# A retention-and-MoE block on one NeuronCore: the ends of the retention reordered on four engines, and one sigmoid moved in the first MoE

## The chip, the cores and the metric

The kernel runs on one core of a Trainium2 chip. The metric is the device time of one execution in microseconds (us); three executions of the kernel before took 453.77, 454.10 and 454.12 us, median 454.1 us. The engines are named as in the profile: PE (TensorE, matrix products), PEld (its weight loads), DVE (VectorE), ACT (ScalarE), POOL (GpSimd), SP (SyncE, which issues most DMAs). Each engine works through its own instruction list in order and waits on semaphores for the others.

## The reference

The input x holds 1024 tokens of width 256 (two sequences of 512). Three stages follow one another, each added to x:

```python
x = x + 0.5 * ffn(layernorm(x))        # first MoE
x = x + attn(layernorm(x))             # retention, then an MLP inside it
x = x + 0.5 * ffn(layernorm(x))        # second MoE, same weights
```

`ffn` is a mixture of experts: a sigmoid router picks 8 of 16 experts per token, normalises their weights (times 2.5), and every expert computes `(silu(h Wg) * (h Wu)) Wd`; two shared slabs of the same form are added without weights. The kernel computes all 16 experts for all tokens and multiplies by the router weight, which is 0 for those not picked. `attn` is a retention layer: q, k, v and a gate from a normalised x, q and k rotated, scores masked causally with a decay, 16 heads of width 16, a root-mean-square norm per head, silu gate, output projection, residual; then root-mean-square norm, an MLP 256 -> 1024 -> 256 with GELU, and a residual again.

## The kernel before

**Tiles and stages.** Tokens lie in T = 8 tiles of 128 partitions; tiles 0 to 3 are half 0, tiles 4 to 7 half 1. Every matrix product of float32 is done as three products of a high and a low part (`three`, L500, L502, L504). So whatever feeds PE is made twice: a "head" by ACT (a Copy with rounding) and a "rest" by DVE or POOL (the source minus the head). PSUM has 8 banks of 512 columns (`ps`); banks 4 to 7 (`ACC` = 4) hold accumulators in the MoE and MLP and scores in the retention.

The time runs as follows: first MoE to about 168 us, retention to about 236 us, MLP to about 292 us, second MoE to the end. The loops of both MoEs go over pairs of slabs ("units": slab, half). The order on every engine is written out by hand, one function per engine and stage; there is no scheduler. An instruction that waits holds all that stands behind it on its engine.

**First MoE, its first two slabs.** `slabs` calls, on every engine, unit (0, half 0), `between(1)`, unit (1, half 0), `between(2)`, unit (0, half 1), `between(3)`, unit (1, half 1), `between(4)`. A unit on PE is `gate_up` (two groups of six products); on ACT it is a Silu, a weight conversion (`head_down` or `head_gate_up`) and the head of the hidden state (`hT_hi`, L1054), which waits for DVE's `hid`; on DVE `hid` and its rest. Between the units runs the router: PE makes the logits of half 1 in `between(2)` right behind `gate_up` of unit (1, half 0); ACT's `probabilities(m, 1)` makes the sigmoid of them (L1062); PE transposes the probabilities in `between(3)` (L685), together with the router weights of half 0 (L693); ACT copies these to `combT` (`keep_weights`, L1079), writes them to HBM with a DMA of its own queue, from where SP loads them broadcast (`bc`) for the routed experts; the first `down` product (L500 in `between(4)`) waits for that copy too, as its bank is the same.

**Retention.** It loops over tiles s = 0 to 7 on every engine, with stages skewed: at step s, tile s gets rotated heads, scores and masks; tile s - 1 its own part, state part and numerators; tile s - 2 its norm and gate; tile s - 3 its output projection. The functions that matter are:

- PE: `heads_transposed` (L809, needs POOL's `qkp`), `state_product` (L841), `project` (q and k, or v and gate, of the next tile), `scores` (L825), `own_transposed` (L856), `numerators` (L866, L872; needs DVE's `o_n` of the tile before), `out_transposed` (L883, needs the gated output `o_g` and ACT's `keep_v` of a later tile), `out_project`, and `transpose_tokens` (L532), which turns normalised tokens for the next product.
- DVE: `rest_of_output` (L1483, `aT_lo`), `under_root` (L1523 to L1526, `f_in`, from ACT's squares L1200), `keep_state`, `add_state`, `add_output` (L1489, `z`), `rotate` (L1476, L1477), four `mask_scores` (L1495, `att`), `scale_heads` (L1532, `o_n`, needs POOL's `f`), `statistics` (L1240, L1243), `normalise` (L1253, `y`), `rest_of_tokens` (L1265, `yT_lo`).
- POOL: `inverse_rms` (L1715, `f`: a power on 128 x 16 values), `add_rotated` (L1708, `qkp`), `gate_output` (L1721, `o_g`), `residual_base` (L1700, the base of `z`), `inverse_root` (L1604 to L1607, `rms` of half 0 ahead of the MLP, "stage 2").

At s = 1, tokens of half 1 are transposed and split for the projections; PE waits for their rest ahead of the product for v and gate of tile 2 (`ylo_done` 8). At s = 7, half 0 is normalised for the MLP: mean squares (`statistics` at the end of s = 6), `inverse_root` on POOL, `normalise` on DVE, `transpose_tokens` on PE into banks 4 and 5 (after the masks of tile 7 have read these banks), head and rest, then `up(0)`, the first product of the MLP. The MLP's function on each engine interleaves the last tiles' ends with its own units: on PE `up(0)`, `out_project(5)`, `up(1)`, `numerators(7)`; on DVE `rest_of_tokens`, `under_root(6)`, and so on; on POOL `inverse_rms(6)`, the weight rests (`gu_lo`, `d_lo`), `inverse_rms(7)`.

Of the kernel before, what the change touches and what calls it, by code (L numbers as in the profile page):

```python
# [57 lines left out]
def build(nc, a):  # L58
    ctx = ExitStack()
    with ctx:  # L60
# [436 lines left out]
        def _(pe):  # L497
# [388 lines left out]
            def out_project(t):  # L886
# [3 lines left out]
                                 k == 0, k == KD - 1)  # L890
                last.then_inc(proj_done, 1)

            def retention():


                transpose_tokens(1, 0)
                down(MOE - 2, 0, 1, "moe0")
                project(0, "qk")
                down(MOE - 1, 1, 1, "moe0")
                project(0, "vg")  # L900
                for s in range(T):
                    heads_transposed(s)
                    state_product(s)
                    if s == 1:
                        transpose_tokens(1, 1, banks=(3, 1))
                    if s >= 3:
                        out_project(s - 3)
                    if s < T - 1:
                        project(s + 1, "qk")
                    scores(s)  # L910
                    if s >= 1:
                        own_transposed(s - 1)
                    if s == 1:
                        pe.wait_ge(ylo_done, 8)
                    if s < T - 1:
                        project(s + 1, "vg")
                    elif s == T - 1:
                        pe.wait_ge(att_done, NB * (T - 1) + KD)
                        transpose_tokens(2, 0)
                    if s >= 1:  # L920
                        numerators(s - 1)
                    if s >= 2:
                        out_transposed(s - 2)
                own_transposed(T - 1)

# [15 lines left out]
        def _(act):  # L941
# [45 lines left out]
            def slab_part(part, between):  # L987
# [32 lines left out]
                def unit(n, j, h, place):  # L1020
                    if part == "moe1" and place == "last" and (j, h) == (1, 1):
                        last_unit()
                        return
                    q, u = unit_of(n, j, h, part), up_unit_of(n, j, h, part)
                    if place == "early" and (h, n - n0) == (0, 3):
                        probabilities(m, 1)
                    act.wait_ge(g_done, u + 1)
                    if old(n) or h == 1:
                        act.wait_ge(hid_done, u - 1)
                    nc.scalar.activation(sg[:, j], ps[:, j, :], ACT.Silu).then_inc(act_done, 1)  # L1030

                    if place == "early":
                        early_unit(n - n0, n, j, h, q, u)
                        return
                    if place == "late":
                        if h == 0 and n < LATE + 2:
                            head_gate_up(n + 2, j, part)
                        elif h == 1 and n < LATE + 2:
                            head_gate_up(n + 4, j, "fc")
                        if h == 0:  # L1040
                            head_down(n, j, part)
                        elif n == MOE - 1:
                            act.wait_ge(vec_in, 16 * 4)
                            head_of_tokens(1, 0, retn_w)
                    elif h == 0:
                        head_down(n, j, part)
                    elif place != "last":
                        head_gate_up(n + 2, j, part)
                    elif n + 2 < LAST:
                        head_gate_up(n + 2, j, part_of(n + 2))  # L1050
                    act.wait_ge(hid_done, u + 1)
                    if old(n):
                        act.wait_ge(down_done, q - 3)
                    nc.scalar.activation(hT_hi[:, j, hidden_slot(n, j, h, part)], hid[:, j], ACT.Copy).then_inc(hhi_done, 1)  # L1054
# [28 lines left out]
            def moe(part):  # L1083
                m = PART[part][2]
                if m == 0:
                    head_of_tokens(3 * m, 0)
                    probabilities(m, 0)

                def between(i):
                    if i == 1:  # L1090
                        keep_probabilities(m, 0)
                        head_of_tokens(3 * m, 1)
                    elif i == 2:
                        probabilities(m, 1)
                    elif i == 3:
                        keep_weights(m, 0)
                        keep_probabilities(m, 1)
                    else:
                        attention_weights()
                        keep_weights(m, 1)  # L1100

                slab_part(part, between if m == 0 else None)
# [100 lines left out]
            def retention():  # L1203
                keep_v(0)
                for s in range(T):
# [9 lines left out]
                    if s < T - 1:  # L1215
                        keep_v(s + 1)
                    else:
                        head_of_tokens(2, 0, final_w)
                    if s >= 1:
                        squares(s - 1)  # L1220

# [13 lines left out]
        def _(dve):  # L1235
# [179 lines left out]
                nc.vector.tensor_tensor(o_g[:], o_n[:], sgate[:, t % KEEP, :], ALU.mult).then_inc(og_done, 1)  # L1415

            def mlp():
                rest_of_tokens(2, 0, final_w)
                under_root(T - 2)
                rest_of_output(T - 3)  # L1420
                add_output(T - 3)
# [114 lines left out]
            def retention():  # L1536
                rotate(0)
                moe_residual("moe0", [2, 3])
                statistics(1, x, of_half(1), after_pairs(0))
                for s in range(T):  # L1540
                    if s >= 3:
                        rest_of_output(s - 3)
                    if s >= 2:
                        under_root(s - 2)
                    if s % NCH < NCH - 1:
                        keep_state(s)
                        add_state(s)
                    if s >= 3:
                        add_output(s - 3)
                    if s + 1 < T:  # L1550
                        rotate(s + 1)
                    if s == 1:
                        rest_of_tokens(1, 1, retn_w, (3, 1))
                    elif s == T - 1:
                        normalise(2, of_half(0), z, rms, False)
                    if s == 0:
                        normalise(1, of_half(1), x, rms, True)
                    mask_scores(s, 0)
                    mask_scores(s, 1)
                    if s >= 2:  # L1560
                        scale_heads(s - 2)
                    mask_scores(s, 2)
                    mask_scores(s, 3)
                    if s == T - 2:
                        statistics(2, z, of_half(0), added)


            nc.vector.memset(cos_t[:, 0, :], 0.0).then_inc(warm_set, 1)
# [19 lines left out]
        def _(pool):  # L1588
# [88 lines left out]
            def mlp():  # L1677
                inverse_rms(T - 2)
                for u in range(MLP):
                    if u < MLP - 2:  # L1680
                        rest_gate_up(MOE + u + 2, u % 2, "fc")
                    if u == 1:
                        inverse_rms(T - 1)
                    elif u >= 2:
                        rest_down(MOE + u, u % 2)
# [37 lines left out]
            def retention():  # L1723
                add_rotated(0)
                inverse_root(1, of_half(1), "twice")
                for s in range(T):
# [3 lines left out]
                        add_rotated(s + 1)  # L1730
                    if s >= 2:
                        gate_output(s - 2)
                    residual_base(s)
                    if s in (2, 3):
                        rest_down(MOE + s - 2, s - 2)
                    elif s == T - 2:
                        inverse_root(2, of_half(0), "rms")

# [76 lines left out]
```

## Time and profile before

| what | value |
|---|---|
| three runs, median | 454.1 us (453.77 to 454.12) |
| the profiled execution's own time | 453.78 us |
| its span, first to last instruction | 451.7 us |
| mean granted clock of PE | 1.000 |
| PE busy | 440.2 us (97%) |
| PEld busy | 372.0 us (82%) |
| DVE busy | 282.2 us (62%) |
| ACT busy | 209.9 us (46%) |
| POOL busy | 176.0 us (39%) |
| chain that ended last: PE | 83% of the span |

All times below are from the start of the span in one profiled execution; its own time is 2.08 us more than the span. A row of the timeline gives start, duration, engine, line, operation, `out<-in`, shape, and in brackets how long the engine had been idle before and what ended that ("issue" means that the profile shows no releaser). Records of PE overlap, as products are pipelined, so the distance between starts tells more than the durations.

### The profile page before, as it was taken

How to read it: one execution, taken by the hardware profiler on the slowest of the kernel's cores; microseconds unless marked ns; L12 is line 12 of the kernel's file. 1: busy time of each engine (PE TensorE's matmuls, PEld its weight loads, DVE VectorE, ACT ScalarE, POOL GpSimd, SP SyncE). 2: the span in 40 equal slices, each digit the busy share in tenths (PEclk: the TensorE clock that was granted, in tenths of full speed). 3: DMA queues.
4: the chain of work that ended last, by engine and by line, in shares of the span. 5: the costliest groups of instructions: out<-in, count | busy, mean ns of one | idle time of the engine just before them, and what ended most of it. 6: DMA issues, size and time to landing. Idle time of an engine off the chain costs nothing.

```text
span 451.7 us, 8524 instructions
## 1 busy us (share of the span) xinstructions
PE 440.2 (97%) x2818; PEld 372.0 (82%) x2818; DVE 282.2 (62%) x534; ACT 209.9 (46%) x389; POOL 176.0 (39%) x173
## 2 busy tenths in 40 slices
PE   8999999999999999999989999999999999999997
PEld 3778888888888887678768997878888888888886
DVE  5745755555555488977786677585554555555546
ACT  4574343343354433444357676765434434434432
POOL 5225622122134225487878776550212212212210
PEclk9999999999999999999999999999999999999999
DMA  8414443345635020000001232340334335334202
GB/s 264 115 52 148 122 122 104 101 119 168 225 118 128 25 70 3 1 0 2 1 2 48 72 111 87 111 128 14 119 98 134 94 96 135 94 94 137 95 22 94
DMA packets 46667, 41.49 MB, mean 92 GB/s; under 512 B 4320, under 2 KB 37360, under 8 KB 46640
## 3 DMA queue, kind: packets, MB, share of 16 engines
q1 hardware_dynamic: 46336, 40.92, 30.5%
q8 instruction: 16, 0.26, 0.2%
q10 hardware_dynamic: 304, 0.21, 0.2%
q14 instruction: 11, 0.09, 0.1%
HBM read 39.94 MB, written 1.18 MB: 91 GB/s over the span
## 4 chain that ended last, share of the span: by engine, by line
PE 83%; DVE 9%; POOL 3%; issue 2%; ACT 2%; DMA 1%; POOLq 0%; DVEq 0%; ACTq 0%
PE ps L500 26%; PE ps L504 26%; PE ps L502 26%; DVE y L1250 2%; POOL f L1715 1%; DVE att L1495 1%; DVE stats L1240 1%; PE ps L825 1%; PE ps L856 1%; DVE hid L1335 1%; PE ps L532 1%; DVE yT_lo L1263 1%; DMA x<-in_x 1%; POOL rstd L1615 1%; DVE yT_lo L1265 1%
## 5 line engine op out<-in xcount | busy, mean ns | idle before, releaser
L500 PE MATMUL ps<-yT_hi,gu_hi 128*128 128x512 f32 (+1 forms) x292 | 115.8, 396 | 0.0
L504 PE MATMUL ps<-yT_lo,gu_hi 128*128 128x512 f32 (+1 forms) x292 | 114.8, 393 | 0.0
L502 PE MATMUL ps<-yT_hi,gu_lo 128*128 128x512 f32 (+1 forms) x292 | 114.8, 393 | 0.0
L1348 DVE TENSOR_TENSOR hT_lo<-hid,hT_hi 128x512 fp32r<-128x512 f32 x71 | 64.5, 908 | 69.3 <-ACT hT_hi L1054 64.4
L500 PE MATMUL ps<-d_hi,hT_hi 128*128 128x256 f32 x320 | 91.0, 284 | 0.4 <-issue 0.4
L502 PE MATMUL ps<-d_hi,hT_lo 128*128 128x256 f32 x320 | 90.5, 283 | 0.0
L504 PE MATMUL ps<-d_lo,hT_hi 128*128 128x256 f32 x320 | 90.4, 283 | 0.0
L1637 POOL TENSOR_TENSOR d_lo<-raw_d,d_hi 128x256 fp32r<-128x256 f32 x48 | 39.5, 822 | 113.9 <-ACT d_hi L971 113.8
L1629 POOL TENSOR_TENSOR gu_lo<-raw_gu,gu_hi 128x512 fp32r<-128x512 f32 x32 | 42.0, 1314 | 90.1 <-ACT gu_hi L965 88.2
L1331 DVE TENSOR_TENSOR sw<-sg,bc 128x512 f32<-128x512 f32 x63 | 45.7, 725 | 43.5 <-ACT sg L1030 43.5
L1030 ACT ACTIVATE sg<-ps 128x512 f32<-128x512 f32 x71 | 42.3, 596 | 55.8 <-PE ps L504 54.9
L504 PEld LDWEIGHTS ps<-yT_lo,gu_hi 128*128 128x128 f32 x292 | 55.1, 189 | 12.4
L500 PEld LDWEIGHTS ps<-d_hi,hT_hi 128*128 128x128 f32 x320 | 60.9, 190 | 4.1 <-issue 0.8
L502 PEld LDWEIGHTS ps<-d_hi,hT_lo 128*128 128x128 f32 x320 | 61.1, 191 | 3.0
L500 PEld LDWEIGHTS ps<-yT_hi,gu_hi 128*128 128x128 f32 x292 | 55.3, 189 | 9.7 <-issue 0.2
L502 PEld LDWEIGHTS ps<-yT_hi,gu_lo 128*128 128x128 f32 x292 | 55.4, 190 | 9.1
L504 PEld LDWEIGHTS ps<-d_lo,hT_hi 128*128 128x128 f32 x320 | 61.1, 191 | 0.0
L1054 ACT ACTIVATE hT_hi<-hid 128x512 fp32r<-128x512 f32 x63 | 39.4, 626 | 25.0 <-DVE hid L1335 24.3
L1335 DVE TENSOR_TENSOR hid<-sw,ps 128x512 f32<-128x512 f32 x63 | 43.3, 687 | 5.8 <-PE ps L504 0.5
L971 ACT ACTIVATE d_hi<-raw_d 128x256 fp32r<-128x256 f32 x48 | 20.0, 416 | 56.9 <-PE ps L504 56.0
L965 ACT ACTIVATE gu_hi<-raw_gu 128x512 fp32r<-128x512 f32 x32 | 20.2, 630 | 20.5 <-PE ps L504 20.2
L1715 POOL TENSOR_TENSOR f<-f_in,nhalf 128x16 f32<-128x16 f32 x8 | 23.3, 2917 | 9.7 <-DVE f_in L1526 9.7
(158 smaller groups left out, 604.4 us busy)
## 6 DMA issues: line engine op xcount, KB each, us to landing
bc<-comb_T SPq DMA_DIRECT2D x64, 256.0 KB, 3.5
raw_gu<-in_Wg SPq DMA_DIRECT2D x32, 128.0 KB, 3.0
raw_gu<-in_Wu SPq DMA_DIRECT2D x32, 128.0 KB, 2.9
raw_d<-in_Wd SPq DMA_DIRECT2D x32, 128.0 KB, 2.1
raw_gu<-in_fc_w SPq DMA_DIRECT2D x16, 128.0 KB, 2.3
raw_d<-in_fc_w SPq DMA_DIRECT2D x16, 128.0 KB, 2.3
x<-in_x SPq DMA_DIRECT2D x4, 256.0 KB, 3.7
cos_t<-in_cos_t SPq DMA_DIRECT2D x4, 256.0 KB, 4.2
```

The source lines that it names most:

```text
L500: nc.tensor.matmul(dst, w_hi, m_hi, start=start, stop=False, skip_group_check=True)
L502: nc.tensor.matmul(dst, w_lo, m_hi, start=False, stop=False, skip_group_check=True)
L504: last = nc.tensor.matmul(dst, w_hi, m_lo, start=False, stop=stop, skip_group_check=True)
L965: nc.scalar.activation(gate_up_of(n, j)[0], raw_gu[:, j], ACT.Copy).then_inc(guhi_done, 1)
L1030: nc.scalar.activation(sg[:, j], ps[:, j, :], ACT.Silu).then_inc(act_done, 1)
L1054: nc.scalar.activation(hT_hi[:, j, hidden_slot(n, j, h, part)], hid[:, j], ACT.Copy).then_inc(hhi_done, 1)
L1331: nc.vector.tensor_tensor(sw[:, j], sg[:, j], bc[:, j, h, :], ALU.mult).then_inc(sw_done, 1)
L1335: nc.vector.tensor_tensor(hid[:, j], weighted[:, j], ps[:, 2 + j, :], ALU.mult).then_inc(hid_done, 1)
L1348: nc.vector.tensor_tensor(hT_lo[:, j, slot], hid[:, j], hT_hi[:, j, slot].bitcast(F32), ALU.subtract).then_inc(hlo_done, 1)
L1629: nc.gpsimd.tensor_tensor(lo.rearrange("p m c i -> p (m c i)"), raw_gu[:, j].rearrange("p m c i -> p (m c i)"), hi.rearrange("p m c i -> p ...
L1637: nc.gpsimd.tensor_tensor(lo, raw_d[:, j], hi.bitcast(F32), ALU.subtract).then_inc(dlo_done, 1)
L1715: nc.gpsimd.tensor_tensor(f[:], f_in[:], nhalf[:], ALU.pow).then_inc(f_done, 1)
```

## The change

On PE, `last_tile` takes the place of the body of step 7: the own part of tile 6 and the output projection of tile 4 come before the scores, and the tokens of half 0 are transposed into bank 0 (first 128 features) and bank 4 (second), of which only the second waits for a mask (of block 0). `out_transposed(3)` moves from the end of step 5 to behind `heads_transposed(6)`. On DVE at s = 1, `rest_of_tokens` moves ahead of `rotate`; the statistics of tiles 0 to 2 move to the end of step 5 and those of tile 3 to behind `add_output(3)` in step 6; in step 7 `under_root(5)` comes first, `normalise` ahead of `add_output`, and `scale_heads(5)` behind the first mask instead of the second. On POOL, `inverse_root` of half 0 takes the place of `residual_base(6)` in step 6; that one moves to step 7, and `residual_base(7)` into the MLP ahead of `inverse_rms(7)`. On ACT in the first MoE, the sigmoid of half 1 moves ahead of the head of the hidden state of unit (1, half 0). No instruction is added or removed.

```diff
 PE
+            def last_tile(s):
+                own_transposed(s - 1)
+                out_project(s - 3)
+                scores(s)
+                for k, bank in enumerate((0, ACC)):
+                    if k == 1:
+                        pe.wait_ge(att_done, NB * s + 1)
+                    for t in range(TH):
+                        pe.wait_ge(y_done, 2 * T + t + 1)
+                        last = nc.tensor.transpose(ps[:, bank, t * P:(t + 1) * P], y[:, t, k * P:(k + 1) * P], ident[:])
+                    last.then_inc(yT_done, 1)
+                numerators(s - 1)
+                out_transposed(s - 2)
                 for s in range(T):
                     heads_transposed(s)
+                    if s == NCH + 2:
+                        out_transposed(s - 3)
                     state_product(s)
+                    if s == T - 1:
+                        last_tile(s)
+                        break
...
-                    elif s == T - 1:
-                        pe.wait_ge(att_done, NB * (T - 1) + KD)
-                        transpose_tokens(2, 0)
                     if s >= 1:
                         numerators(s - 1)
-                    if s >= 2:
+                    if s >= 2 and s != NCH + 1:
                         out_transposed(s - 2)
 ACT
+                    if place == "first" and (j, h) == (1, 0):
+                        head_down(n, j, part)
+                        probabilities(m, 1)
+                        act.wait_ge(hid_done, u + 1)
+                        nc.scalar.activation(hT_hi[:, j, h], hid[:, j], ACT.Copy).then_inc(hhi_done, 1)
+                        return
...
-                    elif i == 2:
-                        probabilities(m, 1)
...
-                        head_of_tokens(2, 0, final_w)
+                        head_of_tokens(2, 0, final_w, (0, ACC))
 DVE
-                rest_of_tokens(2, 0, final_w)
+                rest_of_tokens(2, 0, final_w, (0, ACC))
...
                 for s in range(T):
+                    if s == T - 1:
+                        under_root(s - 2)
                     if s >= 3:
                         rest_of_output(s - 3)
-                    if s >= 2:
+                    if 2 <= s < T - 1:
                         under_root(s - 2)
                     if s % NCH < NCH - 1:
                         keep_state(s)
                         add_state(s)
+                    if s == T - 1:
+                        normalise(2, of_half(0), z, rms, False)
                     if s >= 3:
                         add_output(s - 3)
+                    if s == T - 2:
+                        statistics(2, z, [TH - 1], added)
+                    if s == 1:
+                        rest_of_tokens(1, 1, retn_w, (3, 1))
                     if s + 1 < T:
                         rotate(s + 1)
-                    if s == 1:
-                        rest_of_tokens(1, 1, retn_w, (3, 1))
-                    elif s == T - 1:
-                        normalise(2, of_half(0), z, rms, False)
                     if s == 0:
                         normalise(1, of_half(1), x, rms, True)
                     mask_scores(s, 0)
-                    mask_scores(s, 1)
+                    if s < T - 1:
+                        mask_scores(s, 1)
                     if s >= 2:
                         scale_heads(s - 2)
+                    if s == T - 1:
+                        mask_scores(s, 1)
                     mask_scores(s, 2)
                     mask_scores(s, 3)
-                    if s == T - 2:
-                        statistics(2, z, of_half(0), added)
+                    if s == T - 3:
+                        statistics(2, z, range(TH - 1), added)
 POOL
                     if u == 1:
+                        residual_base(T - 1)
                         inverse_rms(T - 1)
...
-                    residual_base(s)
+                    if s == T - 1:
+                        residual_base(s - 1)
+                    if s == T - 2:
+                        inverse_root(2, of_half(0), "rms")
+                    elif s < T - 1:
+                        residual_base(s)
                     if s in (2, 3):
                         rest_down(MOE + s - 2, s - 2)
-                    elif s == T - 2:
-                        inverse_root(2, of_half(0), "rms")
```

## Rows read from the trace of the kernel before

**Rows 1.** Windows view: us; busy PE, PEld, DVE, ACT, POOL (instructions); clock, DMA share, GB/s.

```profile
230.00:240.00 10.00, 8.96 (x117) 7.18 (x117) 7.48 (x19) 5.82 (x11) 8.27 (x5) 1.00 0.01 2
```

**Rows 2.** Timeline of PE, first MoE: start, duration, line, operation, tiles, [idle before <-releaser].

```profile
19.79 0.39 PE L504 MATMUL ps<-yT_lo,gT_hi 128*16 128x512 f32 x1
...
23.67 0.41 PE L685 MATMUL ps<-ident,probT 16*128 16x16 f32 x4 [0.30 <-ACT probT L1062]
...
27.49 0.36 PE L500 MATMUL ps<-d_hi,hT_hi 128*128 128x256 f32 x1 [0.44 <-issue]
...
33.01 0.39 PE L504 MATMUL ps<-yT_lo,gu_hi 128*128 128x512 f32 x1
33.24 0.60 PE L693 MATMUL ps<-ident,comb 128*16 128x128 f32 x4
```

**Rows 3.** Timeline of ACT, first MoE.

```profile
9.47 1.28 ACT L1062 ACT_TABLE_LOAD   x1
...
11.43 0.59 ACT L1062 ACTIVATE probT<-ps 16x512 f32<-16x512 f32 x1 [0.67 <-PE ps L504]
...
21.09 0.63 ACT L1054 ACTIVATE hT_hi<-hid 128x512 fp32r<-128x512 f32 x1 [2.73 <-DVE hid L1335]
...
23.03 0.59 ACT L1062 ACTIVATE probT<-ps 16x512 f32<-16x512 f32 x1
...
24.93 0.60 ACT L1030 ACTIVATE sg<-ps 128x512 f32<-128x512 f32 x1
...
26.82 0.57 ACT L1079 ACTIVATE combT<-ps 16x512 f32<-16x512 f32 x1
```

**Rows 4.** Timeline of PE, retention and start of the MLP.

```profile
185.59 0.50 PE L500 MATMUL ps<-vg_hi,yT_hi 128*128 128x512 f32 x1 [0.95 <-DVE yT_lo L1265]
...
187.52 0.60 PE L809 MATMUL ps<-ident,qkp 128*128 128x128 f32 x4
...
229.26 0.39 PE L500 MATMUL ps<-o_hi,aT_hi 128*128 128x256 f32 x1 [0.68 <-DVE aT_lo L1483]
...
233.40 1.09 PE L532 MATMUL ps<-ident,y 128*128 128x128 f32 x8 [1.04 <-DVE att L1495]
...
241.05 0.63 PE L866 MATMUL ps<-ident,oT 128*128 128x128 f32 x4 [0.58 <-DVE o_n L1532]
```

**Rows 5.** Timeline of DVE, retention and start of the MLP.

```profile
182.94 0.68 DVE L1476 TENSOR_TENSOR rot_c<-ps,cos_t 128x512 f32<-128x512 f32 x1
...
184.14 1.40 DVE L1265 SCALAR_TENSOR_TENSOR yT_lo<-ps,retn_w,yT_hi 128x512 fp32r<-128x512 f32 x2
...
220.40 0.43 DVE L1483 TENSOR_TENSOR aT_lo<-ps,aT_hi 128x256 fp32r<-128x256 f32 x1 [1.29 <-ACT aT_hi L1193]
...
227.23 1.39 DVE L1240 BATCH_NORM_STATS2 stats<-z 128x6 f32<-128x256 f32 x4
...
231.01 1.14 DVE L1253 TENSOR_SCALAR y<-z,rms 128x256 f32<-128x256 f32 x4 [0.32 <-POOL rms L1607]
...
233.88 0.42 DVE L1532 TENSOR_TENSOR o_n<-ps,f 128x256 f32<-128x256 f32 x1 [0.54 <-POOL f L1715]
...
235.42 1.40 DVE L1265 SCALAR_TENSOR_TENSOR yT_lo<-ps,final_w,yT_hi 128x512 fp32r<-128x512 f32 x2
```

**Rows 6.** Timeline of POOL, retention and start of the MLP.

```profile
184.30 1.27 POOL L1708 TENSOR_TENSOR qkp<-rot_c,rot_s 128x512 f32<-128x512 f32 x1 [3.96 <-DVE rot_s L1477]
...
228.98 0.20 POOL L1604 TENSOR_TENSOR pw<-mv 128x4 f32<-128x4 f32 x1 [0.84 <-DVE mv L1243]
...
230.95 2.90 POOL L1715 TENSOR_TENSOR f<-f_in,nhalf 128x16 f32<-128x16 f32 x1
...
235.10 1.22 POOL L1700 TENSOR_SCALAR z<-x,mv,rstd 128x256 f32<-128x256 f32 x1
...
237.52 2.92 POOL L1715 TENSOR_TENSOR f<-f_in,nhalf 128x16 f32<-128x16 f32 x1 [1.19 <-DVE f_in L1526]
```

**Rows 7.** Timeline of ACT, tile 7 of the retention.

```profile
227.88 0.40 ACT L1200 ACTIVATE sq<-ps 128x272 f32<-128x272 f32 x1 [0.24 <-PE ps L872]
```

More of the change, by code:

```diff
@@ L907, in retention @@
                         out_project(s - 3)
-                    if s < T - 1:
-                        project(s + 1, "qk")
+                    project(s + 1, "qk")
                     scores(s)
@@ L914, in retention @@
                         pe.wait_ge(ylo_done, 8)
-                    if s < T - 1:
-                        project(s + 1, "vg")
-                    elif s == T - 1:
-                        pe.wait_ge(att_done, NB * (T - 1) + KD)
-                        transpose_tokens(2, 0)
+                    project(s + 1, "vg")
                     if s >= 1:
                         numerators(s - 1)
-                    if s >= 2:
+                    if s >= 2 and s != NCH + 1:
                         out_transposed(s - 2)
@@ L1097, in between @@
                         keep_probabilities(m, 1)
-                    else:
+                    elif i == 4:
                         attention_weights()
```

## The prediction

> **What bounds the kernel now.** I read the totals first (PE busy 97% of the span), then PE's waits, then the timeline of each engine around every wait. PE sets the time: in the loops of both MoEs it never idles, so work saved on another engine there is worth nothing, and a change can win only where PE waits. Outside the loops PE stands still in a few places, and the edits sit at several of them. In the first MoE PE idles 0.30 us for ACT's sigmoid and 0.44 us ahead of the first `down` product [rows 2]. The profile names no releaser for the second, but ACT's `combT` ends at 26.82 + 0.57 = 27.39 [rows 3], 0.10 before PE goes on. In the retention PE idles 0.95 us at step 1 for DVE's `yT_lo`, 0.68 for `aT_lo`, 1.04 for a mask in step 7, and in the MLP's start 0.58 for `o_n` [rows 4]. All these follow from an order: what PE needs stands behind something else on DVE, ACT or POOL.
>
> **The change, part by part.**
>
> *Sigmoid.* Now ACT waits 2.73 us for DVE's `hid` ahead of the head at 21.09, and only then come table load, sigmoid (23.03 to 23.62), load again and Silu at 24.93 [rows 3]. So the hole runs from 18.36 to 21.09. The load does not wait for what its activation waits for: the first one ran at 9.47, ended at 10.75, and its sigmoid began at 11.43 after 0.67 of idling [rows 3]. After the change the load runs 18.36 to 19.64. The logits' last product ends at 19.79 + 0.39 = 20.18 [rows 2], and with the 0.04 that an answer takes (`f` ends at 230.95 + 2.90 = 233.85, `o_n` begins at 233.88, [rows 5, 6]) the sigmoid goes 20.22 to 20.81, before 21.09. The head is not delayed, with 0.28 to spare. Behind it (21.72) stands only Silu's load, so Silu begins near 23.03 instead of 24.93: 1.90 earlier. `combT`, which follows at a fixed distance, then ends near 25.5. PE loses both stalls. A product of 0.39 is followed by the next one 0.23 later, so 0.16 of its record overlaps [rows 2]; a stall costs its idle time plus that overlap: 0.30 + 0.16 and 0.44 + 0.16, together 1.06. `combT`'s DMA goes out 1.9 earlier too, ahead of PE's 1.06, so the broadcast loads behind it on SP come no later relative to PE, and the second half's routing on DVE likewise. Bounds: 0.74 (idle alone) to 1.2.
>
> At this point the Trainium skill speaks against the change: ScalarE: Activation LUTs, section What ACT_TABLE_LOAD costs, counts a drain of about 1.38 us beside the load of 1.28, some 2.66 us for every switch. The trace shows the load with 1.28, but its sigmoid at 23.03 and the Silu at 24.93 leave only 1.31 for load and gaps [rows 3]. By the page as an added hold, an estimate, this part would save nothing and the sum would be 1.06 smaller.
>
> *Step 1.* `rest_of_tokens` now stands behind two rotation products: 182.94 to 184.14 is 1.20 [rows 5]. Ahead of them it goes 182.94 to 184.34, and PE's v-and-gate product of tile 2 can follow the own part directly, 0.95 + 0.16 at most earlier. But the rotation now ends 1.32 later (two starts of 0.66), so POOL's `qkp`, which waited for it, moves from 184.30 to 185.62 and ends at 186.89 [rows 6]. PE's `heads_transposed(2)`, now at 187.52 [rows 4], would be ready at 186.5 and has to wait for `qkp` until 186.95: 0.57 gained, 0.4 or more turned into a new wait. The tile's later steps hang on these heads, so 0.57 it is. Bounds: 0.4 (a slower addition on POOL) to 1.0.
>
> *Step 5 and 6.* `out_transposed(3)` and the heads of tile 6 change places. The former waits for ACT's copy of the gate, and ACT's head of its result and `aT_lo` at 220.40 follow it; the heads fill that wait, but the output projection still waits for `aT_lo`. I count 0; without that cover it could cost the few tenths of the transposes. The statistics of three tiles fit into DVE's 1.29 idle before `aT_lo` [rows 5]: four began at 227.23, and the `aT_lo` behind them (0.43 long) ended by 229.26 [rows 4, 5], so they hold DVE for 1.60 at most, and three for about 1.2. That of tile 3 falls into the wait for the next projection. If they did not fit, `aT_lo` and with it PE would be late by the excess.
>
> *Step 7, the largest part.* The `rms` of half 0 waited on POOL for statistics at 228.98, and its power (0.84 idle before, [rows 6]) stood in front of `inverse_rms(5)`, which began at 230.95 and took 2.90. That held `scale_heads(5)` to 233.88, with two masks behind it, then `yT_lo` at 235.42 [rows 5], `inverse_rms(6)` at 237.52 [rows 6], and PE's `numerators(7)` at 241.05 [rows 4]. POOL had been free since 228.98 - 0.84 = 228.14, and 1.22 before that lay the base of tile 6. In its place the power's steps, 230.95 - 228.98 = 1.97, run from 226.92 to 228.89. `under_root(5)` comes first on DVE: squares end at 228.28 [rows 7]. From the end of the two `yT_lo` (235.42 + 1.32 = 236.74) to 237.52 the same operations take 0.78 now, so `inverse_rms(5)` begins at 228.28 + 0.04 + 0.78 = 229.10 and ends at 232.00. `o_n` follows at 232.03. From `o_n` to `yT_lo` two masks stood, 1.54 in all, so 0.34 + 2 x 0.60. Now three stand there, 2.14: `yT_lo` at 234.17, 1.25 earlier. `under_root(6)`, `inverse_rms(6)`, `o_n` of tile 6 and `numerators(7)` keep their distances: 1.25 earlier.
>
> PE must keep up. The heads of tile 7 end at 229.26 - 0.68 = 228.58. The own part, about a third of the three groups ahead of the transposes, fills the stall for `aT_lo`, which ends near 229.4 (0.43 behind `under_root`). These groups took 229.26 to 232.36 [rows 4], so 3.10; from 228.58 they last until 231.68. `y` (1.14 for four tiles, [rows 5]) is done by 230.6. The first four transposes no longer wait for a mask. The second four wait for the mask of block 0, which ends between 231.9 and 232.3; only in the later case does that mask hold `o_n` up, by some 0.25. `up(0)` then waits for `yT_lo`, not for a mask. Bounds of this part: 1.0 to 1.4.
>
> *Moved bases.* Each `residual_base` takes 1.22 on POOL [rows 6]. That of tile 6 now stands where that of tile 7 did, before the 1.19 that POOL waits for `inverse_rms(6)`. That of tile 7 goes in front of `inverse_rms(7)`, where POOL waits for DVE in any case. Cost 0; uncovered, up to 1.22 on the last tile, of which PE would feel part.
>
> **The sum.** 1.06 + 0.57 + 0 + 1.25 = 2.88 us. All are waits of PE upstream of work that is bound by PE, so they should reach the end. The profiled execution took 453.78 us, 2.08 more than its span and 0.32 below the median of 454.1. The sum gives 450.9 from the one and 451.2 from the other; I say 451.0.
>
> **The rivals.**
>
> *POOL or DVE holds the end of the retention.* The power of half 0 ends at 228.89 and `inverse_rms(5)` needs POOL at 229.10: 0.2 of slack, and every tenth beyond is PE's. For it: POOL is busy 8.27 of 10 us there [rows 1], and the base of tile 7 moves beside DVE's work. Against: nothing there grows longer. Half or none of 1.25 is left: a gain of 1.6 to 2.3, 451.7 to 452.4.
>
> *A table switch holds ACT for longer than its load.* Twice 1.28 would bring the sigmoid to 20.92 and its end to 21.51, the head to 22.14 and Silu to 24.71; `combT` comes only 0.22 earlier, and so the sum loses 0.84: about 451.9. The rows of ACT speak against it [rows 3]; the page named above speaks for it.
>
> *The change doesn't do what it says.* The waits come back elsewhere: the head of `hid` behind a late sigmoid, `qkp`, `y`, and the new order yields under 0.9. For it: at step 1 four tenths already do. Then 453.3 to 454.9.
>
> *Slower: the clock of PE.* A pause of about 1.0 us is left before `numerators(7)` and it now stands in a stretch with more waits on either side. The granted clock is 1.00, so 2.4 GHz, in the stretch with the 1.04 pause [rows 1], which speaks against a fall. If it fell to 1.2 GHz, each us of product work would take one more: beyond 2.9 us of such work the gain is used up, beyond 3.8 it is slower, and 5 us of it give 456.
>
> **How the numbers follow.** The forecast has 0.66; its own range is 450.2 to 451.8 (parts at their bounds sum to 2.1 and 3.6). The held end of the retention has 0.14, the table switch 0.06, no effect 0.08, the clock 0.06. A range of 450.2 to 452.4 takes in the forecast and the first two rivals and leaves out 0.14 and some of the edges. 0.2% (0.9 us) is about what can be told from no change here. Faster by more: 0.66 + 0.14 + 0.06 = 0.86; within: 0.08; slower: 0.06.
>
> **What would show it.** In the first MoE: the sigmoid before the head at 21.1, Silu near 23.0, no PE idle before L685 and the first `down`, and the retention beginning 1.1 earlier. At step 1: no wait for `yT_lo`, a new one of about 0.4 for `qkp`. At the end: `inverse_rms(5)` directly behind the power of half 0, `scale_heads(5)` 1.85 earlier and `yT_lo` 1.25 earlier in that frame, PE's pause before `numerators(7)` about 1.0. The prediction is wrong if a gain is there at the end of a stage but not at the end of the span, or if POOL's power or `qkp` delays more than said.

## The result and the profile after

The changed kernel took 451.73 us (median of four runs, 451.42 to 451.92), the kernel before 454.11 in the same runs: 2.38 us less, a ratio of 0.9949 with a 95% interval of 0.9937 to 0.9961. The forecast was 451.0, inside a range of its own of 450.2 to 451.8, so the change is faster as said. The gain is 0.5 us smaller than the sum of 2.88. The profiled execution was the slowest of the four, 451.92 us, with a span of 449.8.

The view of PE's waits, of after, in us in total, number and longest: the masks of tile 7 (1.04, [rows 4]), the sigmoid, the unnamed pause ahead of `down` [rows 2] and the `yT_lo` of step 1 are no longer among the large ones.

```profile
PE ps L500 <- DVE aT_lo L1503: 1.0, 2, 0.5
PE ps L866 <- DVE o_n L1552: 0.8, 1, 0.8
...
PE ps L809 <- POOL qkp L1736: 0.5, 2, 0.3
PE ps L500 <- ACT qkT L1191: 0.2, 1, 0.2
PE ps L904 <- DVE att L1515: 0.2, 1, 0.2
```

Lines have moved: 1046 is the Silu, 1084 the sigmoid, 904 the transposes of `last_tile`, 1429 DVE's rest of the hidden state, 1435 the gate of the last tiles, 1503 `aT_lo`, 1552 `o_n`, 1728 `residual_base`, 1743 `inverse_rms`.

Where the time went is best read off starts of PE's instructions that both kernels have. The table gives their shift against before, in us, less the shift of the first logits product, which lies ahead of every edit (between 0.06 and 0.48 us there, and it differs from run to run). It also holds the experiments.

| kernel | retention begins (L809, tile 0) | step 3 | `numerators(7)` | `out_transposed(7)` | last product | median |
|---|---|---|---|---|---|---|
| after | -1.02 | -1.52 | -2.63 | -2.36 | -2.09 | 451.73 |
| e1 sigmoid alone | -1.06 | -1.05 | -1.04 | -1.02 | -1.09 | 452.83 |
| e2 step 1 alone | 0.01 | -0.51 | -0.49 | -0.48 | -0.49 | 453.42 |
| e3 end alone | 0.01 | 0.02 | -1.10 | -0.85 | -0.87 | 453.12 |
| e4 base back | -1.04 | -1.57 | -2.65 | -2.65 | -2.45 | 451.25 |
| e5 `out_transposed(3)` back | -1.02 | -1.53 | -2.62 | -2.36 | -2.35 | 451.65 |
| e6 base behind `f` | -1.07 | -1.57 | -2.67 | -2.70 | -0.44 | 452.53 |
| e7 state behind rotation | -1.05 | -1.92 | -3.01 | -3.00 | -2.76 | 451.09 |
| e8 rests split | -1.08 | -1.61 | -2.79 | -2.80 | -2.78 | 451.29 |
| e9 scores first | -1.02 | -1.49 | -2.46 | -2.47 | -2.40 | 451.37 |
| e10 e8, statistics later | -1.04 | -1.53 | -3.24 | -3.13 | -2.54 | 451.34 |
| e11 e7, e8, e9 | -1.07 | -1.89 | -2.76 | -2.75 | -2.85 | 451.32 |
| e12 e11, statistics later | -1.06 | -1.91 | -2.87 | -2.90 | -2.45 | 451.32 |

So of after the first MoE gave 1.02, step 1 0.50, the retention's end 1.11, and 0.27 was given back between `numerators(7)` and `out_transposed(7)`. The last 0.27 (-2.36 to -2.09) was lost at the start of the second MoE, in these rows of ACT and PE of after:

```profile
290.63 0.42 ACT L987 ACTIVATE late_d_hi<-raw_d 128x256 fp32r<-128x256 f32 x1 [1.82 <-DMA raw_d<-in_sWd]
...
298.11 1.47 PE L532 MATMUL ps<-ident,y 128*128 128x128 f32 x8
```

ACT's wait for a weight transfer (`raw_d`) holds Silu behind it, DVE's `hid` and `y` behind that, and the eight transposes of `y` on PE then take 1.47. In after, e4 and e7 this wait is 1.80 to 1.82 and the transposes take 1.46 or 1.47; in the other eleven traces the wait is 1.41 to 1.59 and they take 1.25 to 1.36. So the last column of after, e4 and e7 holds 0.26 to 0.31 that came back there. These three executions also took longer than the median of their kernels. One execution of each kernel was profiled, and none shows what made the transfer late, so whether an edit has a part in it stays open.

First MoE, timeline of ACT, of after (start, duration, engine, line, operation, tiles, idle time before and what ended it):

```profile
18.61 1.28 ACT L1084 ACT_TABLE_LOAD   x1
20.45 0.59 ACT L1084 ACTIVATE probT<-ps 16x512 f32<-16x512 f32 x1 [0.56 <-PE ps L504]
21.33 0.63 ACT L1055 ACTIVATE hT_hi<-hid 128x512 fp32r<-128x512 f32 x1 [0.29 <-DVE hid L1355]
21.98 1.28 ACT L1046 ACT_TABLE_LOAD   x1
23.27 0.60 ACT L1046 ACTIVATE sg<-ps 128x512 f32<-128x512 f32 x1
...
25.16 0.57 ACT L1101 ACTIVATE combT<-ps 16x512 f32<-16x512 f32 x1
```

The load lies in the hole that was there [rows 3], the sigmoid is over at 21.04, and the head still waits for DVE's `hid`, 0.29 more. Silu starts 1.66 earlier than before in this clock and `combT` as much; this clock runs 0.22 later, so it is 1.88 against the logits. PE, same kernel, has neither of its two pauses [rows 2]:

```profile
23.53 0.42 PE L685 MATMUL ps<-ident,probT 16*128 16x16 f32 x4
...
26.75 0.28 PE L500 MATMUL ps<-d_hi,hT_hi 128*128 128x256 f32 x1
```

Retention and MLP, timeline of PE, of after:

```profile
186.17 0.66 PE L809 MATMUL ps<-ident,qkp 128*128 128x128 f32 x4 [0.29 <-POOL qkp L1736]
...
187.51 0.50 PE L500 MATMUL ps<-qk_hi,yT_hi 128*128 128x512 f32 x1 [0.22 <-ACT qkT L1191]
...
219.59 0.39 PE L500 MATMUL ps<-o_hi,aT_hi 128*128 128x256 f32 x1 [0.47 <-DVE aT_lo L1503]
...
238.64 0.63 PE L866 MATMUL ps<-ident,oT 128*128 128x128 f32 x4 [0.85 <-DVE o_n L1552]
```

The wait of 0.95 for `yT_lo` [rows 4] became 0.29 for `qkp` and 0.22 for what hangs on it. The pause ahead of `numerators(7)` is longer than before (0.85 against 0.58, [rows 4]) and yet it ends 1.11 earlier by this stage: PE comes to it sooner than `o_n` does.

### The profile page after: what moved, and what is told of

The parts are those of the page before. It is cut to its first block, busy times and chain, and to the rows that moved or that the text cites. A ratio compares the mean times of both kernels' runs of the same rounds, so it can differ in the third digit from the quotient of the medians.

```text
span 449.8 us, 8524 instructions
## 1 busy us (share of the span) xinstructions
PE 441.0 (98%) x2818; PEld 372.1 (83%) x2818; DVE 283.6 (63%) x534; ACT 209.9 (47%) x389; POOL 175.9 (39%) x173
## 4 chain that ended last, share of the span: by engine, by line
PE 87%; DVE 7%; POOL 2%; issue 2%; ACT 2%; DMA 1%; DVEq 0%; ACTq 0%; POOLq 0%; SPq 0%
PE ps L500 27%; PE ps L504 26%; PE ps L502 26%; DVE y L1270 2%; PE ps L825 1%; PE ps L856 1%; PE ps L510 1%; PE ps L532 1%; DVE att L1515 1%; POOL f L1743 1%; PE ps L866 1%; DVE yT_lo L1285 1%; PE ps L809 1%; DMA raw_d<-in_sWd 1%; PE ps L872 1%
```

## The experiments

**Do the parts add?** e1, e2 and e3 each put one part of the change's diff into the kernel before: its part on ACT in the first MoE; `rest_of_tokens` of step 1; everything from step 5 on (the rest of the diff, unchanged).

```diff
 e1
+                    if place == "first" and (j, h) == (1, 0):
+                        head_down(n, j, part)
+                        probabilities(m, 1)
...
 e2
+                    if s == 1:
+                        rest_of_tokens(1, 1, retn_w, (3, 1))
                     if s + 1 < T:
                         rotate(s + 1)
...
```

> The kernel before with the moved sigmoid alone. Theory (three separate gains that add up; 0.27 us of the last one given back by residual_base(7)): the retention's first heads (L809) 1.03 us earlier relative to the router's first logits, time 1.0 us less, 453.1. Rival (the parts interfere: each alone gives what was forecast, 1.06 + 0.57 + 1.25, and some is lost when they meet): 1.06 less, the same here within what can be told; the sum of the three runs decides.

> The kernel before with rest_of_tokens ahead of the rotation at step 1 alone. Theory: the wait for yT_lo (0.95) goes, a wait for qkp comes, 0.5 us less, 453.6. Rival (parts interfere): 0.57 less.

> The kernel before with the retention's end alone (steps 5 to 7 and the bases; sigmoid and step 1 as before). Theory: 1.12 us earlier at numerators(7), 0.85 at out_transposed(7), time 0.85 less, 453.25. Rival (parts interfere): 1.25 less, 452.85. The sum of e1 to e3 is 2.4 by the theory and 2.9 by the rival.

Medians: 452.83 (ratio 0.9971, 0.9959 to 0.9983), 453.42 (0.9985, 0.9977 to 0.9994) and 453.12 (0.9987, 0.9976 to 0.9998), beside 454.05 of before. By PE's last product the parts give 1.09, 0.49 and 0.87, together 2.45; after had 2.36 behind `out_transposed(7)`. They add. In the table each part moves its own place, and the shift then stays to the end. The medians sum to 1.22 + 0.63 + 0.93 = 2.78, by themselves nearer to the 2.9 of the rival than to the 2.4 of the theory, but each difference has a spread of some tenths. The starts decide.

**What gave back 0.27?** In after, on POOL and then on DVE:

```profile
238.90 0.73 POOL L1652 TENSOR_TENSOR gu_lo<-raw_gu,gu_hi 128x256 fp32r<-128x256 f32 x1 [0.17 <-ACT gu_hi L979]
239.61 2.19 POOL L1728 TENSOR_SCALAR z<-x,mv,rstd 128x256 f32<-128x256 f32 x1
241.78 2.92 POOL L1743 TENSOR_TENSOR f<-f_in,nhalf 128x16 f32<-128x16 f32 x1
...
245.37 0.73 POOL L1664 TENSOR_TENSOR d_lo<-raw_d,d_hi 128x256 fp32r<-128x256 f32 x1
```

```profile
238.94 1.84 DVE L1429 TENSOR_TENSOR hT_lo<-hid,hT_hi 128x512 fp32r<-128x512 f32 x2
...
241.23 0.18 DVE L1546 SCALAR_TENSOR_TENSOR f_in<-ssq,den 128x16 f32<-128x16 f32 x1
...
245.46 0.93 DVE L1435 TENSOR_TENSOR o_g<-o_n,sgate 128x256 f32<-128x256 f32 x1
```

The base of tile 7 took 2.19 instead of 1.22 [rows 6] beside DVE's two rests. So `inverse_rms(7)` began not with its input (241.41) but at 241.78, the weight rests behind it came later, and one of them fell on the gate `o_g`, which took 0.93. e4 moves the base back:

```diff
                     if u == 1:
-                        residual_base(T - 1)
                         inverse_rms(T - 1)
...
                     if s == T - 1:
                         residual_base(s - 1)
+                        residual_base(s)
```

> The changed kernel with residual_base(7) in step 7 again, behind residual_base(6), instead of in the MLP ahead of inverse_rms(7). Theory (the base beside DVE's rests takes 2.19 us, makes POOL late, and its weight rests then slow gate_heads(7) from 0.67 to 0.93): inverse_rms(7) begins right behind f_in, out_transposed(7) 0.27 earlier, time 0.25 less than the changed kernel, 451.45. Rival (that loss comes from DVE's own order and not from the base): no difference, 451.7.

It took 451.25 us (0.9936, 0.9923 to 0.9949), 0.48 below after, of which the starts of PE at `out_transposed(7)` explain 0.29. POOL and DVE of e4:

```profile
232.12 2.44 POOL L1727 TENSOR_SCALAR z<-x,mv,rstd 128x256 f32<-128x256 f32 x2
...
241.50 2.90 POOL L1742 TENSOR_TENSOR f<-f_in,nhalf 128x16 f32<-128x16 f32 x1 [1.85 <-DVE f_in L1546]
...
245.13 0.74 POOL L1664 TENSOR_TENSOR d_lo<-raw_d,d_hi 128x256 fp32r<-128x256 f32 x1
```

```profile
245.47 0.67 DVE L1435 TENSOR_TENSOR o_g<-o_n,sgate 128x256 f32<-128x256 f32 x1
```

Two bases in one place take 2.44, `inverse_rms(7)` begins with its input, `o_g` is over 0.25 sooner, and `out_transposed(7)` keeps the whole gain (-2.65). e6 puts the base behind `inverse_rms(7)` instead:

```diff
                     if u == 1:
-                        residual_base(T - 1)
                         inverse_rms(T - 1)
+                        residual_base(T - 1)
```

> The changed kernel with residual_base(7) behind inverse_rms(7) in the MLP instead of ahead of it. Theory (the loss at out_transposed(7) is the meeting of POOL's weight rests with gate_heads(7)): inverse_rms(7) begins 0.35 earlier, but gate_heads(7) stays slower than 0.67 and out_transposed(7) keeps 0.1 to 0.3 of its delay. Rival (the loss is only that inverse_rms(7) begins late): out_transposed(7) comes 0.27 earlier, as in e4.

At `out_transposed(7)` the rival held (-2.70), as `o_g` took only 0.42. With e4 this ties the 0.27 to the place of the base. But the kernel took 452.53 (0.9974, 0.9957 to 0.9992), and neither outcome had that. POOL, DVE, PE and ACT of e6:

```profile
244.40 1.27 POOL L1728 TENSOR_SCALAR z<-x,mv,rstd 128x256 f32<-128x256 f32 x1
...
249.97 0.88 POOL L1634 TENSOR_TENSOR rms<-pw,nhalf 128x3 f32<-128x3 f32 x1
...
250.88 1.84 DVE L1273 TENSOR_SCALAR y<-z,rms 128x256 f32<-128x256 f32 x3 [2.79 <-POOL rms L1634]
...
257.11 0.77 PE L532 MATMUL ps<-ident,y 128*128 128x128 f32 x5 [0.76 <-DVE y L1273]
...
261.08 0.42 ACT L979 ACTIVATE gu_hi<-raw_gu 128x256 fp32r<-128x256 f32 x1 [1.09 <-DMA raw_gu<-in_fc_w]
```

The base lies on POOL ahead of the weight rests and the `rms` of tiles 4 to 6. In e4 that `rms` began at 248.80 and its `y` at 249.71; here all is 1.17 later, and PE waits 0.76 us for the `y` of tile 7. In e4 PE reached these transposes at 255.67, three tiles took 0.49, and `y` of tile 7 was over at 256.00: about 0.1 of slack. This is the next bound, and it comes back below. ACT then waits for a weight transfer, and PE has three waits for `y` between 274 and 276, 1.42 in all, where e4 has one of 0.41; that chain I did not take apart. The profiled execution took 453.66, 1.13 above the median. Behind the transposes at 257.11 the shift is -1.62. This first loss, 1.08, is near what the medians of e4 and e6 differ by (1.28), so the other executions need not have the second.

**Was the move in step 5 worth nothing?** e5 is after with `out_transposed(3)` back at the end of step 5.

```diff
-                    if s == NCH + 2:
-                        out_transposed(s - 3)
...
-                    if s >= 2 and s != NCH + 1:
+                    if s >= 2:
                         out_transposed(s - 2)
```

> The changed kernel with out_transposed(3) at the end of step 5 again. Theory (both orders wait for the same copies of ACT): out_project(3) and numerators(7) at the same place within 0.05 us, time the same. Rival (the moved transposes are worth the 0.36 that PE idled before them): out_project(3) 0.3 later, time 0.3 more.

451.65 us (0.9944, 0.9924 to 0.9964); the shifts are those of after to 0.01 as far as `out_transposed(7)`. PE then pauses 0.36 ahead of `out_transposed(3)` instead of 0.47 ahead of the projection. Worth 0, as forecast.

**What remains at step 1?** e7 is e4 with DVE's `add_state(1)` behind the rotation, so that `qkp` starts sooner.

```diff
-                        add_state(s)
+                        if s != 1:
+                            add_state(s)
...
                     if s + 1 < T:
                         rotate(s + 1)
+                    if s == 1:
+                        add_state(s)
```

> e4 (base of tile 7 back in step 7) with add_state(1) moved behind the rotation at step 1. Theory (what is left at step 1 is the chain add_state, yT_lo, rotation, qkp): qkp 0.36 earlier, the wait of 0.29 ahead of L809 gone, heads of tile 3 (L809) 0.3 to 0.4 earlier than in e4, time 450.9. Rival (the wait is then taken over by ACT's copies of v and gate ahead of state_product): under 0.15 earlier.

451.09 us (0.9926, 0.9908 to 0.9945), the lowest median here. PE of e7 has only the second of the two new waits:

```profile
185.83 0.66 PE L809 MATMUL ps<-ident,qkp 128*128 128x128 f32 x4
...
187.17 0.50 PE L500 MATMUL ps<-qk_hi,yT_hi 128*128 128x512 f32 x1 [0.22 <-ACT qkT L1191]
```

It gains 0.35 at step 3 and keeps it (0.31 at the last product). So 0.35 of what step 1 fell short of its pause was `qkp`, as the forecast had it.

**What remains at the end?** e8 is e4 with `under_root(6)` between DVE's two `yT_lo`. e9 is e4 with `scores(7)` ahead of `out_project(4)` on PE, and two masks ahead of `add_output(4)` and `o_n` on DVE.

```diff
 e8 (DVE, mlp)
-                rest_of_tokens(2, 0, final_w, (0, ACC))
+                rest_of_tokens(2, 0, final_w, (0, ACC), [0])
                 under_root(T - 2)
+                rest_of_tokens(2, 0, final_w, (0, ACC), [1])
 e9 (PE, last_tile; DVE, step 7)
-                out_project(s - 3)
                 scores(s)
+                out_project(s - 3)
...
+                    if s == T - 1:
+                        mask_scores(s, 0)
+                        mask_scores(s, 1)
                     if s >= 3:
                         add_output(s - 3)
...
```

> e4 with under_root(6) between the two halves of yT_lo for the MLP. Theory (numerators(7) hangs on the chain yT_lo, under_root(6), inverse_rms(6), o_n): inverse_rms(6) 0.66 earlier, PE's wait of 0.86 ahead of numerators(7) shrinks, up(0)'s second half 0.4 to 0.5 later, numerators(7) 0.4 to 0.66 earlier, time 450.7. Rival (DVE's statistics of tiles 4 and 5 hold o_n instead of f): 0.1 or less.

> Base: the kernel of e4 (residual_base(7) back in step 7). Edit: in step 7 TensorE issues scores(7) ahead of out_project(4), and VectorE masks the first two groups of scores(7) ahead of add_output(4), with o_n(6) behind them. Theory (what remains at retention's end is that o_n(6) and the masks wait for scores that stand behind a projection that nobody needs soon): the wait of 0.63 us of the first mask on TensorE goes, scores(7) and the end of the masks come 0.7 to 0.9 us sooner, the rests of yT about 0.75 us sooner, the numerators of tile 7 0.5 to 0.75 us sooner than in e4: 450.5 to 450.8 us against 451.25 of e4. Rival (o_n(6) now stands behind two masks, so the transposed copy of tile 6, the numerators and the squares of tile 6 come no sooner, and f(7) still sets the end): under 0.2 us against e4, 451.1 to 451.4 us.

e8 took 451.29 (0.9932, 0.9913 to 0.995), e9 451.37 (0.9939, 0.9926 to 0.9952): both are within the times of their rivals. In e8 `f` was there at 237.32, but `add_output(5)` and the statistics of tiles 4 and 5 stood ahead of `o_n` on DVE:

```profile
236.68 0.42 DVE L1510 TENSOR_TENSOR z<-ps,z 128x256 f32<-128x256 f32 x1 [1.43 <-PE ps L504]
237.03 0.74 DVE L1260 BATCH_NORM_STATS2 stats<-z 128x6 f32<-128x256 f32 x2
237.69 0.30 DVE L1263 BATCH_NORM_AGGREGATE mv<-stats 128x2 f32<-128x6 f32 x2
237.90 0.40 DVE L1553 TENSOR_TENSOR o_n<-ps,f 128x256 f32<-128x256 f32 x1
```

In e9 PE now waits for ACT's `bc` ahead of the scores. The projection had covered that wait in after, and the scores came only 0.2 sooner (229.14 in e4), 0.1 of it the shift between the two clocks; the two masks then held `o_n`:

```profile
228.91 1.15 PE L825 MATMUL ps<-bc,qkT 32*128 32x256 f32 x16 [0.62 <-ACT bc L1200]
...
232.16 0.63 PE L866 MATMUL ps<-ident,oT 128*128 128x128 f32 x4 [0.34 <-DVE o_n L1552]
...
238.76 0.63 PE L866 MATMUL ps<-ident,oT 128*128 128x128 f32 x4 [0.58 <-DVE o_n L1552]
```

e10 is e8 with these statistics behind `scale_heads(6)` and `gate_heads(6)`; e11 is e7, e8 and e9 in one; e12 is e11 with the edit of e10.

```diff
-                statistics(2, z, [T - 4, T - 3], added)
                 scale_heads(T - 2)
                 gate_heads(T - 2)
+                statistics(2, z, [T - 4, T - 3], added)
```

> Base: the kernel of e8 (e4 with under_root(6) between the two rests of yT). Edit: on VectorE the statistics of tiles 4 and 5 go behind scale_heads(6) and gate_heads(6). Theory (in e8 the factor f was there at 237.32 us, and the statistics, 0.74 and 0.30 us, held o_n until 237.90): o_n starts at about 237.4, the wait of 0.42 us ahead of the numerators of tile 7 goes to under 0.1, and the kernel takes 0.3 to 0.45 us less than e8's 451.29: 450.85 to 451.0 us. Rival (o_n is held by add_output(5), which waits for TensorE until 236.68, or by f itself): 0.15 us or less, 451.15 to 451.35 us. Further rival: the statistics, later by 0.8 us, hold the rms of tiles 4 to 6 and the first normalisation of z behind them, slower by 0.3 us or more than e8.

> e4 with the edits of e7, e8 and e9 together (add_state(1) behind the rotation of step 1; under_root(6) between the two rests of yT; scores(7) ahead of the projection of tile 4). Theory (the gains lie at different places and add): 0.35 of e7, 0.15 of e8 and what e9 shows, so 0.5 us and e9's gain below e4: 450.0 to 450.3 us. Rival (e8's and e9's edits free the same wait, that of the numerators of tile 7 on o_n): no better than e9 with 0.35 us taken off, and up to 0.2 us worse than the sum.

> e11 with the edit of e10 (statistics of tiles 4 and 5 behind gate_heads(6)). Theory: with the rests and f sooner, the statistics are what stands ahead of o_n, so 0.3 to 0.5 us below e11: 449.6 to 450.0 us. Rival (add_output(5) or f holds o_n): within 0.15 us of e11.

451.34 (0.9939, 0.9926 to 0.9951), 451.32 (0.9946, 0.9932 to 0.996) and 451.32 (0.9939, 0.9926 to 0.9952). In e10 the theory held at its place: the wait for `o_n` is gone and `numerators(7)` comes 0.45 sooner than in e8. The mechanism of the further rival took it back, though the kernel is not 0.3 slower than e8 as that rival had it, and 451.34 is a time that the first rival allows: DVE is 0.5 later with `f_in(7)`, POOL 0.5 later with `f`, and the `rms` of tiles 4 to 6 comes at 248.98 instead of 248.57. DVE and PE of e10:

```profile
237.47 0.43 DVE L1553 TENSOR_TENSOR o_n<-ps,f 128x256 f32<-128x256 f32 x1 [0.23 <-POOL f L1743]
...
255.27 0.81 DVE L1273 TENSOR_SCALAR y<-z,rms 128x256 f32<-128x256 f32 x1 [1.34 <-POOL rms L1635]
...
256.14 0.77 PE L532 MATMUL ps<-ident,y 128*128 128x128 f32 x5 [0.49 <-DVE y L1273]
```

The wait is that of e6, at the same transposes. e11 shows e9's waits, 0.61 for `bc`, 0.34 and 0.42 for `o_n`. Its median met neither outcome (the theory had 450.0 to 450.3, the rival about 451.0); two of its six executions took over 452.4. PE's starts speak for the rival: step 3 comes 0.40 sooner than in e9 and `numerators(7)` 0.30, so e8's edit added nothing.

e12 is no better than e11 in time, as its rival had it: 0.34 for `o_n` is left and 0.36 for `y` is new. What holds `o_n` there is POOL. POOL and DVE of e12:

```profile
232.25 2.49 POOL L1732 TENSOR_SCALAR z<-x,mv,rstd 128x256 f32<-128x256 f32 x2
234.71 2.92 POOL L1747 TENSOR_TENSOR f<-f_in,nhalf 128x16 f32<-128x16 f32 x1
...
237.66 0.42 DVE L1553 TENSOR_TENSOR o_n<-ps,f 128x256 f32<-128x256 f32 x1 [0.70 <-POOL f L1747]
```

`f_in` was over at 234.09, but the two bases that e4 had put side by side end only at 234.74, so `f` begins 0.6 late; in e11 it does so too (235.00 against 234.39). In its first place the base met DVE's rests, and here it meets an `f` that could start sooner.

So past e7 the end of the retention can still be pulled forward by tenths, but in e10 and e12 PE then waits for the `y` of tile 7. In both the moved statistics also make the `rms` ahead of that `y` later, by about 0.4 against e8 and e11, so a gain at `numerators(7)` that leaves `y` where it is was not tried.

## Why the prediction was right or wrong

- *Sigmoid, 1.06.* Right, in size and in every place: 1.02 in after, 1.06 alone. The rival that ACT is held for longer by a table switch fell: each load has 1.28 and the Silu starts 0.01 behind the second one. In all fourteen traces a load begins 0.02 behind the operation before it. The drain of about 1.38 us that the Trainium skill counts (ScalarE: Activation LUTs, section What ACT_TABLE_LOAD costs) does not show; its figure for the load agrees.
- *Step 1, 0.57.* 0.50. The new wait for `qkp` was foreseen at 0.4 or more and measured 0.29; the 0.22 behind it, for ACT's copy of the heads, was not named.
- *Steps 5 and 6, 0.* Right: e5 for the transposes, and the heads of tile 7 in after still have the -1.52 of step 3, so the moved statistics cost nothing either.
- *End, 1.25.* 1.11 in after, 1.10 alone. `f` of tile 5 ended at 227.79 + 2.90 = 230.69, but the first mask waited 0.63 for PE's scores and held `o_n` until 230.89. The forecast had named that later case and priced it at 0.25, then summed without it; it came true at 0.16 (230.89 against 230.69 and the 0.04 that an answer takes), which is what is missing here. POOL and DVE of after:

```profile
227.79 2.90 POOL L1743 TENSOR_TENSOR f<-f_in,nhalf 128x16 f32<-128x16 f32 x1 [0.21 <-DVE f_in L1546]
```

```profile
230.28 0.69 DVE L1515 TENSOR_TENSOR att<-ps,causal 128x512 f32<-128x512 f32 x1 [0.63 <-PE ps L825]
230.89 0.41 DVE L1552 TENSOR_TENSOR o_n<-ps,f 128x256 f32<-128x256 f32 x1
```

- *Moved bases, 0.* This is the step that failed: 0.27. The cover that was named, POOL's wait ahead of `inverse_rms(7)`, was 1.25 us in the kernel before (its row below), enough for a base of 1.22. In after it would have been about 1.8 (from 239.63, the end of `gu_lo`, to 241.41, that of `f_in`; e4 has 1.85), but the base took 2.19 there. That one operation slows another was in no term. e3, with 0.25 lost at the same place in the kernel before, and e4 and e6, without a loss, show the cause.

```profile
243.85 2.90 POOL L1715 TENSOR_TENSOR f<-f_in,nhalf 128x16 f32<-128x16 f32 x1 [1.25 <-DVE f_in L1526]
```

- *The sum.* 2.88 less 0.04, 0.07, 0.14 and 0.27 is 2.36, what PE shows at `out_transposed(7)`, and the medians give 2.38. That the two agree so closely is partly luck: the profiled execution had only 2.09 left at the last product, so the step "they should reach the end" did not hold there for the 0.27 that went with the late transfer. The time lies 0.73 above 451.0: 0.5 from the sum, the rest because 451.0 was set between 450.9 and the 451.2 that the sum gives from the median of before. 451.73 is near the upper end of the forecast's own range and just inside that of the rival in which POOL or DVE holds the retention's end (451.7 to 452.4). This rival was right in part: DVE held `o_n` for 0.16, waiting for PE itself. Its main reason, POOL busy with the power of half 0, did not come true, as `f` began 0.21 after that power was done. The granted clock was 1.00, that is 2.4 GHz, from 230 to 240 us, the stretch with the pause of 0.85; the slower rival fell.

## What to carry to other kernels

When work moves into an idle gap of an engine, compare the gap with what the operation costs beside its new neighbours, not with what it cost alone: here 1.22 became 2.19 and the gap no longer held it. When PE waits at a place, list the waits that follow with their slack before more is gained there: the `y` of tile 7 had about 0.1 us, and in e10 and e12 PE waited 0.49 and 0.36 for it. A new home for an operation has to be looked at again when what stands behind it comes sooner, as with the two bases in e11 and e12. Edits at separate waits of the bounding engine add up, and shifts of its own instructions show this more sharply than medians.

## What the runs showed of the hardware

DVE's operations with two inputs in SBUF and POOL's rests exclude one another. Such a DVE operation that begins while a rest runs on POOL ends a fixed time after that rest: `o_g`, 0.42 alone, 0.28 to 0.30 after it, whether its record is 0.48, 0.67 or 0.93 long; `hT_lo`, 0.68 alone, 0.54 to 0.55 after it. Over the fourteen traces this holds for 25 of 26 `o_g` and 865 of 872 `hT_lo`; five of the other `hT_lo` began within 0.02 of the rest and went first, two were held by a second rest. In after, `d_lo` ends at 245.37 + 0.73 = 246.10 and `o_g` at 246.39; in e4 245.87 and 246.14. It was to be read in the kernel before too, where a record of 0.67 for `o_g` ends 0.28 after POOL's `d_lo`:

```profile
247.51 0.74 POOL L1637 TENSOR_TENSOR d_lo<-raw_d,d_hi 128x256 fp32r<-128x256 f32 x1
```

```profile
247.86 0.67 DVE L1415 TENSOR_TENSOR o_g<-o_n,sgate 128x256 f32<-128x256 f32 x1
```

With one input in PSUM there is no such effect: the 126 `hid<-sw,ps` of 128x512 that begin while a rest runs take 0.69, as alone. The slow base fits: `gu_lo` held the first `hT_lo` to 239.63, both rests then ended at 240.78, and the base at 241.80, some 1.0 after them. The Trainium skill has the rule (SBUF — State Buffer, section Who interferes with whom): a VectorE instruction with two SBUF inputs contends with a GpSimd one that reads SBUF, and the one that comes first makes the other wait. The rests agree with 0.28 and 0.55, and the `hid` with 0.69. POOL's power on 128 x 16 values, which reads SBUF too, does not: an `hT_lo` of after at 243.86 ran in 0.68 in the middle of an `inverse_rms` that took 2.92, and it took 0.68 in the same place of all fourteen traces. There the measurement decides.
